# A nine-stage transformer kernel: transfers of 111 rows sent as 96 and 15, and three stage starts reordered

**Profile.** One profiled execution on the slowest core, in us unless ns is written; L12 is line 12 of the kernel. 1 busy time (PEld: TensorE's weight loads), 2 busy tenths in 40 slices (PEclk: granted clock), 3 DMA queues, 4 the chain that ended last, 5 costly groups with the idle time before them and its releaser, 6 DMA issues. The chain is left out here.

```text
span 2173.6 us, 32276 instructions
## 1 busy us (share of the span) xinstructions
PE 1809.4 (83%) x9586; PEld 1192.9 (55%) x9586; DVE 1121.5 (52%) x3596; ACT 753.5 (35%) x1859; POOL 529.3 (24%) x719
## 2 busy tenths in 40 slices
PE   3299999997988899687858999478889999973998
PEld 3144444434665677555635666336666666652766
DVE  5277677764245766645442443346666666641111
ACT  1034444441321154222201111146665666621221
POOL 1110011003001122211122333123444444530122
PEclk9889999998997999899968999769999999976999
DMA  5454345509600000161111221130100000002341
GB/s 161 127 100 77 77 100 102 94 8 308 270 0 0 1 1 1 58 264 34 26 29 39 67 64 52 58 127 8 26 22 12 21 25 20 20 20 80 123 156 52
DMA packets 81760, 153.89 MB, mean 71 GB/s; under 512 B 23403, under 2 KB 65274, under 8 KB 77668
## 3 DMA queue, kind: packets, MB, share of 16 engines
q1 hardware_dynamic: 58586, 124.40, 19.8%
q0 software_dynamic: 19872, 19.73, 3.5%
q10 hardware_dynamic: 3161, 8.13, 1.5%
HBM read 90.78 MB, written 64.62 MB: 71 GB/s over the span
## 5 line engine op out<-in xcount | busy, mean ns | idle before, releaser
L2485 POOL TENSOR_SCALAR l_P<-l_P,l_ri 111x111 f32<-111x111 f32 (+1 forms) x256 | 177.5, 710 | 214.0 <-DVE l_ri L2654 213.7
L765 ACT ACTIVATE PT<-psT 111x666 f32<-111x666 f32 x192 | 139.3, 726 | 168.8 <-PE psT L863 168.2
L2744 ACT ACTIVATE l_P<-l_S,l_nm 111x111 f32<-111x111 f32 (+2 forms) x384 | 179.3, 471 | 35.9 <-DVE l_nm L2647 35.7
L662 DVE TENSOR_REDUCE mx<-psS 111x2 f32<-111x666 f32 x192 | 159.6, 848 | 31.5 <-PE psS L848 30.9
L874 PE MATMUL psO<-PT,vS 111*32 111x333 f32 x768 | 147.2, 462 | 0.1
L2864 PE MATMUL l_psP<-ident,l_P 111*111 111x111 f32 x768 | 105.2, 275 | 32.2 <-DVE l_PT L2663 26.1
L2864 PEld LDWEIGHTS l_psP<-ident,l_P 111*111 111x111 f32 x768 | 92.1, 183 | 63.2 <-issue 33.7
L2647 DVE CUSTOM_DVE_ANT_0 l_S<-l_psA,l_am 111x111 f32<-111x111 f32 (+1 forms) x256 | 79.1, 331 | 76.4 <-PE l_psA L2850 64.2
L2261 PE MATMUL t_psH<-expert_w,t_xT 128*128 x224 | 103.1, 605 | 1.6 <-DVE t_xT L2195 1.2
L2284 PE MATMUL t_psY<-expert_w,t_hT 128*128 x448 | 101.5, 380 | 0.7 <-DVE t_yb L2211 0.7
L2139 ACT ACTIVATE t_hg<-t_psH 128x512 f32<-128x512 f32 x56 | 33.4, 597 | 186.3 <-PE t_psH L2261 186.3
(11 more groups left out here) (420 smaller groups left out, 3732.8 us busy)
## 6 DMA issues: line engine op xcount, KB each, us to landing
xs_scratch<-zeros SPq DMA_DIRECT2D x30, 896.0 KB, 24.4
expert_w<-in_moe_dram SPq DMA_DIRECT2D x8, 2048.0 KB, 25.3
c_w<-in_moe_dram SPq DMA_DIRECT2D x16, 1024.0 KB, 7.4
qs<-halves_scratch SPq DMA_DIRECT2D x128, 83.5 KB, 3.2
ks<-halves_scratch SPq DMA_DIRECT2D x112, 83.5 KB, 4.0
halves_scratch<-high SPq DMA_DIRECT2D x32, 167.0 KB, 4.6
halves_scratch<-low SPq DMA_DIRECT2D x32, 167.0 KB, 4.8
c_xb<-xs_scratch SPq DMA_DIRECT2D x8, 667.3 KB
```

Source lines behind the costliest of these rows:

```text
L662: v.tensor_reduce(mx[J % 2][:, t, c:c + 65:64], psS[s % 2][0:TT, :, 0:T], AX.X, ALU.max, negate=True).then_inc(max_done, 1)
L765: s_.activation(PT[jp % 2][:, :, a, :], psT[0:TT, :, 0:T], ACT.Exp).then_inc(exp_done, 1)
L2485: r = g.tensor_scalar(Pt, Pt, ri[:, c % 2, 2 * t + half:2 * t + half + 1], None, ALU.mult)
L2744: s_.activation(P[c % 4][:, half, at(t):at(t + 1)], Sm[:, half, at(t):at(t + 1)], ACT.Exp, bias=nm[:, c % 2, i:i + 1], scale=-1.0, accum_o ...
```

**Timings so far.**

| what | value |
|---|---|
| median of 3 runs | 2174.61 us (2170.18 to 2179.5) |
| profiled execution: its time, its span | 2175.37 us, 2173.6 us |
| TensorE matmul busy | 1809.4 us (83%) |
| VectorE busy | 1121.5 us (52%) |
| ScalarE busy | 753.5 us (35%) |
| GpSimd busy | 529.3 us (24%) |
| mean granted TensorE clock | 0.925 of full speed |
| mean DMA rate over the span | 71 GB/s |

**Reference program.**

```python
h = tok(x)                                   # 3-level Haar transform, gated bands, inverse transform: (8, 256, 256)
h = concatenate([h, txt], axis=1)            # (8, 333, 256)
h = h + L0_attn(layernorm(h))                # 16 heads
h = h + L0_ffn(layernorm(h))                 # gated recurrence
h = h + L1_attn(layernorm(h))                # associative scan
h = h + L1_ffn(layernorm(h))                 # quantised linear layers with LoRA
h = h + L2_attn(layernorm(h))                # one masked head
h = h + L2_ffn(layernorm(h))                 # 8 experts, top 1
h = h + L3_attn(layernorm(h))                # 16 heads, 4 key/value heads, rotated queries, ALiBi, 1 + sum in the softmax
h = h + L3_ffn(layernorm(h))                 # 8 experts, capacity 333
```

**Change tried.** A helper sends rows 0 to 95 and rows 96 to 110 as two transfers, and is used for reads and stores of tiles of 111 rows. The tokeniser makes its details quarter by quarter, GpSimd's additions in the rebuilding move to VectorE, the loads of weights move from ScalarE's queue to SyncE's, and the reads of batches 1 to 7 move into the first attention's block. The last attention has a semaphore for each weight, its first pieces go round eight banks, ScalarE evicts the first values, and the wait for `h` moves to the first output piece. In the last experts the biases' loads move from GpSimd's queue to SyncE's.

```diff
+def send_rows(eng, out, src, landed):
+    eng.dma_start(out[0:WIDE], src[0:WIDE]).then_inc(landed, 16)          # WIDE = 96
+    eng.dma_start(out[WIDE:TT], src[WIDE:TT]).then_inc(landed, 16)
...
 # tokenise, SyncE (the four loads of weights and of txt stood on ScalarE's queue)
+            for i in range(4):
+                sync.wait_ge(img_in[i], 16)
+            sync.dma_start(sh.h[IMG - 2 * TT:TT, 2:NTILES:NT, :], ins["txt"].rearrange("b q c -> q b c")).then_inc(txt_in, 16)
+            sync.dma_start(sh.w[:, 0:3, :, :], ins["w"][:, 0:3, :, :]).then_inc(sh.weights_in, 16)
+            send_rows(sync, sh.rows[:, :, :], ins["rows"].partition_broadcast(TT), sh.weights_in)
+            sync.dma_start(sh.w[:, 3:, :, :], ins["w"][:, 3:NW, :, :]).then_inc(sh.late_weights_in, 16)
+            sync.dma_start(sh.w_last[:, :, :, :], ins["w"][:, NW:, :, :]).then_inc(sh.late_weights_in, 16)
...
-            sync.dma_start(h0_rows[16:128, 8:16, :], out[16:128, 8:16, :]).then_inc(h0_rest, 16)
             sync.wait_ge(h0_half, 16)
             sync.wait_ge(h0_first, 16)
-            sync.dma_start(sh.h[:, 0:2, :], h0[0:2 * TT, :].rearrange("(t p) c -> p t c", p=TT)).then_inc(h_first, 16)
+            send_rows(sync, sh.h[:, 0:2, :], h0[0:2 * TT, :].rearrange("(t p) c -> p t c", p=TT), h_first)
+            sync.dma_start(h0_rows[16:128, 8:16, :], out[16:128, 8:16, :]).then_inc(h0_rest, 16)
             sync.wait_ge(h0_rest, 16)
-            later = h0[IMG:B * IMG, :].rearrange("(b q) c -> q b c", q=IMG)
-            for t in range(2):
-                sync.dma_start(sh.h[:, NT + t:NTILES:NT, :], later[t * TT:(t + 1) * TT]).then_inc(sh.h_rest, 16)
...
 # tokenise, GpSimd: hi = e1 + e2 and e1 - e2 are taken out; VectorE makes them in synthesis
+                v.scalar_tensor_tensor(hi[:, 0:rows:2, :], dt[2], w(2), e, ALU.mult, ALU.add)
+                v.scalar_tensor_tensor(hi[:, 1:rows:2, :], dt[2], nw(2), e, ALU.mult, ALU.add)
...
 # tokenise, VectorE
+            for i in range(4):
+                dve.wait_ge(img_in[i], 16)
+                columns(img, 4 * i, 4 * i + 4, 256)
+                dve.drain()
+                even, odd, to = slice(4 * i, 4 * i + 4, 2), slice(4 * i + 1, 4 * i + 4, 2), slice(2 * i, 2 * i + 2)
+                v.tensor_tensor(dt[:, 0, to], s[:, even, :], s[:, odd, :], ALU.subtract)
+                v.tensor_tensor(dt[:, 1, to], d[:, even, :], d[:, odd, :], ALU.add)
+                v.tensor_tensor(dt[:, 2, to], d[:, even, :], d[:, odd, :], ALU.subtract).then_inc(det_ready, 1)
+                v.tensor_tensor(a1[:, to, :], s[:, even, :], s[:, odd, :], ALU.add)
...
 # attention16, SyncE, ahead of its first store
+            later = h0[IMG:B * IMG, :].rearrange("(b q) c -> q b c", q=IMG)
+            for t in range(2):
+                send_rows(sync, sh.h[:, NT + t:NTILES:NT, :], later[t * TT:(t + 1) * TT], sh.h_rest)
+            sync.dma_start(sh.h[0:32, NT + 2:NTILES:NT, :], later[2 * TT:2 * TT + 32]).then_inc(sh.h_rest, 16)
+            sync.dma_start(sh.h[32:IMG - 2 * TT, NT + 2:NTILES:NT, :], later[2 * TT + 32:IMG]).then_inc(sh.h_rest, 16)
...
 # alibi_attention
+        first_bank = [psM[:, :], psO[:, :]] + [ps[:, half, :] for ps in (psP, psB, psA) for half in range(2)]
+        def bank(n):
+            return first_bank[n % 8] if isinstance(n, int) and n < N0 else psM[:, :]
...
-                sync.dma_start(ang[:, half, :], ins["l_ang"].partition_broadcast(128)).then_inc(w_in, 16)
+                sync.dma_start(ang[:, half, :], ins["l_ang"].partition_broadcast(128)).then_inc(ang_in, 16)
...
-            sync.dma_start(sh.h[:, :, :], routed.ys[:, 0:D].rearrange("(n p) c -> p n c", p=TT)).then_inc(h_in, 16)
+            sync.dma_start(wo[:, :, :], ins["l_wo"]).then_inc(wo_in, 16)
             fetch(1, 2)
+            send_rows(sync, sh.h[:, :, :], routed.ys[:, 0:D].rearrange("(n p) c -> p n c", p=TT), h_in)
...
-            dve.wait_ge(w_in, 16 * 7)
+            dve.wait_ge(ang_in, 32)
...
+            dve.wait_ge(wq_landed, 16)
...
+                    if j == 0:
+                        dve.wait_ge(h_in, 32)        # in piece "out"
...
-            for n, (kind, j) in enumerate(START):
-                piece(kind, j, 0, 0, n)
-            dve.wait_ge(h_in, 16)
...
-                if some(n):
+                if not isinstance(n, int) or n >= N0:
                     pe.wait_ge(piece_out, n)
+                elif n >= 8:
+                    pe.wait_ge(piece_out, n - 7)
...
 # capacity_experts, SyncE (the biases stood on GpSimd's queue)
-                    sync.dma_start(xb[p][:, :, :], xs[bass.ds(e * CAP, CAP), :].rearrange("(t p) c -> p t c", p=TT)).then_inc(x_in[p], 16)
+                    send_rows(sync, xb[p][:, :, :], xs[bass.ds(e * CAP, CAP), :].rearrange("(t p) c -> p t c", p=TT), x_in[p])
                 load(0, 0)
+                sync.dma_start(b1[:, :, :], ins["c_b1"]).then_inc(b_in, 16)
+                send_rows(sync, b2[:, :, :], ins["c_b2"].partition_broadcast(TT), b_in)
                 load(1, 1)
```

More of the change, by code:

```diff
@@ L35 @@
 E = 8
+WIDE = 96
 WD_COLS = 30 * 48 + 2 * 64
@@ L141, in tokenise @@
         e1 = [sb("e11", [128, n1]), sb("e12", [128, n2])]
-        e2 = [sb("e21", [128, n1]), sb("e22", [128, n2])]
-        hi1, hi2 = sb("hi1", [128, RB, 128]), sb("hi2", [128, 8, 64])
         wd = sb("wd", [128, WD_COLS])
@@ L158, in tokenise @@
         (wd_in, gb_in, txt_in, h_done, dots_done, dots_ready, summed, z_ready, exp_done, ez_ready, image_ready,
-         group_ready, ident_ready, mhalf_ready, det_ready, turn_done, turn_out, e_ready, hi_ready, h0_first,
+         group_ready, ident_ready, mhalf_ready, det_ready, turn_done, turn_out, e_ready, h0_first,
          h_first) = (sem(n) for n in (
@@ L162, in tokenise @@
              "ez_ready", "image_ready", "group_ready", "ident_ready", "mhalf_ready", "det_ready", "turn_done",
-             "turn_out", "e_ready", "hi_ready", "h0_first", "h_first"))
+             "turn_out", "e_ready", "h0_first", "h_first"))
         img_in = [sem(f"img_in{i}") for i in range(4)]
@@ L170, in det_of, with column @@
             c = 4 * g
-            return 1 + c // 8 if c < G1 else 4 if c + 4 <= G1 + G2 else 5
+            return 1 + (c + 3) // 6 if c < G1 else 5 if c + 4 <= G1 + G2 else 6
+        def column(c):
+            quarter, j, half = c // 6, c % 6 // 2, c % 2
+            return 8 * j + 2 * quarter + half
         def chunk(c):
             if c < G1:
+                c = column(c)
                 return det1[:, :, :].rearrange("p j n -> p (j n)")[:, 128 * c:128 * c + 128]
@@ L185, in weights @@
             if c < G1:
-                return 112, 48, wd[:, 48 * c:48 * c + 48], c == 0, c == G1 - 1
+                at = 48 * column(c)
+                return 112, 48, wd[:, at:at + 48], c == 0, c == G1 - 1
             if c < G1 + G2:
@@ L201, in _ @@
             sync.dma_start(h0_rows[0:16, 8:16, :], out[0:16, 8:16, :]).then_inc(h0_first, 16)
-            sync.dma_start(h0_rows[16:128, 8:16, :], out[16:128, 8:16, :]).then_inc(h0_rest, 16)
             sync.wait_ge(h0_half, 16)
             sync.wait_ge(h0_first, 16)
-            sync.dma_start(sh.h[:, 0:2, :], h0[0:2 * TT, :].rearrange("(t p) c -> p t c", p=TT)).then_inc(h_first, 16)
+            send_rows(sync, sh.h[:, 0:2, :], h0[0:2 * TT, :].rearrange("(t p) c -> p t c", p=TT), h_first)
+            sync.dma_start(h0_rows[16:128, 8:16, :], out[16:128, 8:16, :]).then_inc(h0_rest, 16)
             sync.wait_ge(h0_rest, 16)
-            later = h0[IMG:B * IMG, :].rearrange("(b q) c -> q b c", q=IMG)
-            for t in range(2):
-                sync.dma_start(sh.h[:, NT + t:NTILES:NT, :], later[t * TT:(t + 1) * TT]).then_inc(sh.h_rest, 16)
-            sync.wait_ge(sh.weights_in, 48)
+            sync.wait_ge(sh.weights_in, 64)
         @block.gpsimd
@@ L228, in _ @@
                             channel_multiplier=-1).then_inc(group_ready, 1)
[L229 to L237, removed]
             pool.wait_ge(h_done, 1)
@@ L245, in _ @@
             act.dma_start(sh.cols[:, :, :], ins["cols"]).then_inc(sh.weights_in, 16)
[L246 to L252, removed]
             for g in range(NG):
@@ L261, in _ @@
                 w = 4 if lv else 7
-                nc.scalar.activation(e1[lv][:, part], det[lv][:, 1, part], ACT.Copy, scale=ez[:, w + 1:w + 2])
-                nc.scalar.activation(e2[lv][:, part], det[lv][:, 2, part], ACT.Copy,
-                                     scale=ez[:, w + 2:w + 3]).then_inc(e_ready, 1)
+                nc.scalar.activation(e1[lv][:, part], det[lv][:, 1, part], ACT.Copy,
+                                     scale=ez[:, w + 1:w + 2]).then_inc(e_ready, 1)
             act.wait_ge(h0_half, 16)
             act.wait_ge(h0_first, 16)
[L267 to L270, removed]
+            act.dma_start(sh.h[0:32, 2, :], h0[2 * TT:2 * TT + 32, :]).then_inc(h_first, 16)
+            act.dma_start(sh.h[32:IMG - 2 * TT, 2, :], h0[2 * TT + 32:IMG, :]).then_inc(h_first, 16)
```

(103 more changed lines are left out.)

**After the run.** The kernel now needs 2.4% less time.

The changed kernel took 2120.82 us (median of 4 runs, 2118.5 to 2125.59) where the kernel before took 2172.39 us beside it: 51.6 us less, a ratio of 0.9761 with a 95% interval of 0.9729 to 0.9792. The profiled span fell from 2173.6 to 2120.9 us.

The account below looks back on a forecast made before the run. The kernel was taken as a chain of stages with barriers between, so time off a stage's start comes off the end nearly whole: 2174.6 - 12 - 23 - 5 = 2134.6 us, predicted as 2135 us, range 2112 to 2154.

Parts of the forecast that it names:

- Tokeniser and first attention: First stage start, up to and behind the first barrier: claimed 12 us less in all.
- The quarters: Tokeniser: first chunks exist near 9 us, not 15.12, but the last quarter sets later groups; 4 us credited.
- the rebuilding without GpSimd: Tokeniser: VectorE takes over GpSimd's additions, its small operations beside them should run faster alone; 1 us.
- the one on the barrier: Barrier before first attention: moving reads SyncE issues for 14.29 us behind it frees 8 us; first attention then shares their queue.
- should also shorten the reads: Tokeniser and first attention: sending 111 rows as two transfers should also shorten the reads; no size of its own.
- Last attention: Start of the last attention, up to its first softmax row: claimed 23 us less in all.
- the angles: Last attention: VectorE waits for seven transfers until 1403.12; the angles alone should be there 6 us earlier.
- the banks: Last attention: eleven pieces round eight banks instead of one save about 0.8 us each, an estimate; 9 us.
- the moved wait for `h`: Last attention: with the wait at the output pieces, first softmax row begins near 1418, not 1441.14; no separate size.
- Last experts: Start of the last experts, where TensorE is idle 32.21 us before its first rows: claimed 5 us less.
- both forces: Last experts: a faster load saves time, but VectorE waits for biases now behind it in the queue; 5 us together.
- The slower end: Whole kernel: split does not speed rows, added issues delay first attention's stores and expert loads; near 2190 us, slower 0.02.

**Why the prediction was right, and where its sizes were not.**

The prediction said 2135 us, 39.6 us less than before, in three terms; measured were 2120.8 us and 51.6 us less. All three stage starts became shorter, as it said, and all three by more.

**The main cause.** Two causes share the gain. One is that 111 rows are sent as 96 and 15: without it, and with all the rest in place, the kernel took 2157.9 us, 37.1 us more; alone on the kernel before it gave 20.4 us. The other is the new start of the last attention, which gave 30.0 us alone on the kernel before, without the split. Which of the two is larger stays open, as the new start was not timed alone on top of the split. They do not simply add: everything without the split was only 16.8 us faster than before, 13 us less than the new start of the last attention alone. In the trace of that run the last attention kept 26.6 us, but the last experts took 6.4 us longer than before, with the biases behind a slow load on the same queue, and the first attention ended 3.2 us later: it was 5.5 us ahead at its first row maximum and then lost 8.7 us in its loop, which is another matter (below).

**Why the split counts.** While reads of 111 rows run nearly alone, the DMA engines' mean busy share is 0.19 to 0.20, close to three of sixteen (0.1875), at 70 to 79 GB/s; with the same reads split the share is 0.70 and more, at 173 to 210 GB/s. SyncE then also issues faster: the reads of seven batches held it 14.29 us before and about 4 us after. The Trainium skill, page "DMA: Bandwidth & Descriptors", section "Why a DMA increments its semaphore by 16 and not by 1", states that a transfer is spread over the largest number of engines, up to 16, that divides the size of its slowest dimension on both sides. By that rule 111 rows get 3 engines, 96 get 16 and 15 get 15. The trace agrees, with its share of 0.19 to 0.20.

**Tokeniser and first attention: 12 us predicted, 23.5 measured at the first row maximum and 15.4 at the stage's end.** The quarters gave 4.4 us (4 were said), the rebuilding without GpSimd 1.8 us (1 was said), and the store and read of the first rows 4.6 us (no number was said). The step that was mis-sized is the one on the barrier: moving the reads of batches 1 to 7 behind it was to free 8 us. GpSimd's wait there did fall, from 8.2 to 0.7 us, and the move is enough for that: with the reads moved and not split it was 0.3 us. But the stage did not get those 8 us. Without the split it began 15.5 us earlier than before, and its first row maximum came only 5.5 us earlier, since its stores stood behind 19 us of issuing. The split alone, with the reads still in front of the barrier, brought the wait to 0.3 us as well and the first row maximum 15.6 us forward. With the split in place the move is hardly worth anything: with the reads put back in front of the barrier, still split, the kernel took 2122.8 us, not told apart from 2120.8. The sentence on the split, "should also shorten the reads", held the main term and gave it no number.

At the first row maximum this stage was ahead by 23.5 us, and it gave 8.1 us back; that its end came out near the 12 us is luck in part. Two batches of its loop took 53.3 us each, where they had taken 49.3 and 47.9 us in the trace of the kernel before: at the loop's return VectorE stopped for 2.7 and again for 1.5 us, TensorE waited 3.9 us, and its granted clock fell to 0.5 (1.2 GHz). Eight idle instructions put at the beginning of VectorE's stream removed both stops, brought these batches to 45.5 us and took the kernel to 2105.2 us. So this loss comes from where the instructions lie, not from the transfers of data.

**Last attention: 23 us predicted, 27.9 measured at the first softmax row and 30.2 at the stage's end.** The 23 us were more than their own terms: 6 for the angles and 9 for the banks leave 8 for the moved wait for `h`, whose row shows 5.8. The angles came 6.9 us earlier (6 were said). The step that was mis-sized is that of the banks: 9 us were said, and from the rotated query weights to the first scores the time fell from 25.5 to 9.4 us, by 16.1. About 4 us of that are the two keys, which no longer wait for the query weights. The rest is the banks: with the one bank back the kernel took 12.9 us more, and TensorE stayed at a granted clock of 0.5 through all queries, where with eight banks it reached 0.99 in their middle. Through one bank the queries stood 2.02 us apart, round eight banks 1.1 us apart while the clock was still at 0.5 and 0.56 us apart after it rose. The estimate of 0.8 us per piece is about the first of these steps, 0.9 us, at an unchanged clock; the second was not in it. The moved wait for `h` gave 4.7 us, from 5.8 between first scores and first row to 1.1.

**Last experts: 5 us predicted, 7.0 measured.** The direction of both forces was right. TensorE had its rows 5.5 us after the issue instead of 14.8, and then VectorE waited for the biases until 10.2 us, about as long as before (10.0). Without the split the biases held it until 23.3 us, and the stage took 202.6 us, where it had taken 196.2 before and took 189.2 after.

**The slower end** was put on the split doing nothing and the longer queues eating the gain. Its mechanism is real: without the split only 16.8 us of the gain were left. It did not make the kernel slower than before.

**What to carry to other kernels.**

Look at the DMA share while a transfer runs nearly alone: here 111 rows ran at 0.19 to 0.20, about three engines of sixteen, and sending them as 96 and 15 was worth 20 us alone and 37 us with the reordering in place. Moving a slow transfer to another place only moves the wait, to whatever stands behind it on its queue, so shorten it first. At a stage's start, let matrix products run without waiting for evictions, and count the clock that this brings; and where an engine in a loop stops on "issue" at the loop's return, look for instruction packets there in the DMA view and try moving its code by a few instructions.

**What the runs showed that was not expected.**

Eight one-column memsets at the beginning of VectorE's stream made the kernel 15.6 us faster, because VectorE's stops at the return of a loop some 235 us later (2.7 and 1.5 us) fell to 0.2 us, and TensorE kept its clock. The traces show what came with the stops. In the changed kernel ten packets of instructions, 8 KB each, moved on one DMA queue from 225 to 420 us, three of them around the loop's first return; the kernel before moved ten there as well. With the memsets that queue moved none in this stretch. Which engine these packets were for is not marked, so that they were VectorE's is read from their coming and going with its stops. The Trainium skill, page "Runtime: NRT & Kernel Launch", section "Instruction fetch mechanics", states that a taken branch to a place outside the pages of code held by the engine waits for a fetch. The traces agree with that: the stops of 2.7 and 1.5 us come with these packets and go with them.
